# Swapping the stationary and the moving operand of a one-hot segment sum, so that the sums arrive transposed

### What is the reference?

```python
x_ij = jnp.concatenate([m_s, m_v, m_w, m_t], axis=1)      # messages of an edge
agg = jax.ops.segment_sum(x_ij, idx_i, num_segments=n)    # only the first 8*128 columns are used
S = agg[:, :2 * F] @ (W1_s / np.sqrt(2 * F))
V = jnp.einsum('nmi,mc->nci', agg[:, 2 * F:8 * F].reshape(n, 2 * F, 3), W1_v) / np.sqrt(2 * F)
S = shifted_softplus(S)
S = S @ (W2_s / np.sqrt(C))
V = jnp.einsum('nci,cd->ndi', V, W2_v) / np.sqrt(C)
```

### What was edited?

Message blocks of 128 x 128 become the stationary operand and the 125 one-hot columns stream, once for each of eight blocks; the loop over blocks is outside the loop over tiles. `summed` is incremented by the products of the last block. `acc` holds channels on partitions, and the mixing products read it. The transposes, their ScalarE copies, AT and the two semaphores between them are gone; the loads of the expert weights wait on `sv_psum` in their place.

```diff
+    SUM = 8 * NT
...
-                    sp.wait_ge(aT_psum, 2 * (e - 2))
+                    sp.wait_ge(sv_psum, min(NB, -(-(e - 2) * KD * OUT // SUM)))
...
-            def evac_sums(t):
-
-                act.wait_ge(aT_psum, t + 1)
-                if t >= 2:
-                    act.wait_ge(sv_psum, t - 1)
-                for b in range(2):
-                    last = a.activation(AT[:, t % 2, 4 * b:4 * b + 4, 0:NT],
-                                        PS[:, 4 * (t % 2) + b, 0:4 * NT].rearrange("p (k n) -> p k n", n=NT), ACT.Copy)
-                last.then_inc(aT_ready, 1)
...
-                dst_ap = acc[0:NT, ds(word, MSG)]
+                dst_ap = acc[:, ds(word, SUM)].rearrange("p (b n) -> p b n", b=2)
                 b = 2 * (q % PSS)
-                v.tensor_tensor(dst_ap, dst_ap, PS[0:NT, b:b + 2, :].rearrange("p b n -> p (b n)"), ALU.add)\
-                    .then_inc(flushed, 1)
+                v.tensor_tensor(dst_ap, dst_ap, PS[:, b:b + 2, 0:4 * NT], ALU.add).then_inc(flushed, 1)
...
-                for t in range(n):
-                    te.matmul(PS[0:NT, b, :], OH[:, q % OHS, t, 0:NT],
-                              GB[:, q % GBS, t, 1:5, :].rearrange("p k n -> p (k n)"),
-                              start=(t == 0), stop=(t == n - 1))
-                pe.wait_ge(b_ready, q + 1)
-                for t in range(n):
-                    te.matmul(PS[0:NT, b + 1, :], OH[:, q % OHS, t, 0:NT],
-                              MB[:, q % MBS, t, 0:4, :].rearrange("p k n -> p (k n)"),
-                              start=(t == 0), stop=(t == n - 1)).then_inc(summed, 1)
+                for k in range(8):
+                    if k == 4:
+                        pe.wait_ge(b_ready, q + 1)
+                    for t in range(n):
+                        part = GB[:, q % GBS, t, 1 + k, :] if k < 4 else MB[:, q % MBS, t, k - 4, :]
+                        last = te.matmul(PS[:, b + k // 4, k % 4 * NT:(k % 4 + 1) * NT], part, OH[:, q % OHS, t, 0:NT],
+                                         start=(t == 0), stop=(t == n - 1))
+                        if k == 7:
+                            last.then_inc(summed, 1)
...
-            def transpose_sums(t):
-                if t >= 2:
-                    pe.wait_ge(aT_ready, t - 1)
-                if t >= 8:
-                    pe.wait_ge(logit_read, t - 7)
-                for k in range(8):
-                    last = te.transpose(PS[:, 4 * (t % 2) + k // 4, (k % 4) * NT:(k % 4 + 1) * NT],
-                                        acc[0:NT, t * MSG + k * C:t * MSG + (k + 1) * C], idn)
-                last.then_inc(aT_psum, 1)
+            def sums_of(t, k, n):
+
+                return acc[:, t * SUM + k * NT:t * SUM + (k + n) * NT]
...
-                    te.matmul(PS[:, bank, 0:NT], w1s[:, k, :], AT[:, h, 7 * k, 0:NT], start=(k == 0), stop=(k == 1))
+                    te.matmul(PS[:, bank, 0:NT], w1s[:, k, :], sums_of(t, 7 * k, 1), start=(k == 0), stop=(k == 1))
...
             pe.wait_ge(flushed, GROUPS)
-            transpose_sums(0)
-            transpose_sums(1)
             first_mixing(0)
             for t in range(NODE_STEPS):
-                if t + 2 < NB:
-                    transpose_sums(t + 2)
```

More of the change, by code:

```diff
@@ L284, in gps_layer @@
         c4 = Late()
-        AT = c4(2 * 8 * P).rearrange("p (s k n) -> p s k n", s=2, k=8)
-        comb_t = AT.rearrange("p s k n -> p (s k n)")[:, 0:NB * NT].rearrange("p (t n) -> p t n", t=NB)
+        comb_t = c4(2 * 8 * P)[:, 0:NB * NT].rearrange("p (t n) -> p t n", t=NB)
         XS_at = c4.at
@@ L419, in gps_layer @@
         we_split_h, we_split_l = sem("expert_w_high_ready"), sem("expert_w_low_ready")
-        aT_psum, aT_ready = sem("sumsT_psum"), sem("sumsT_ready")
         sv_psum, s_abs, s_ln, s_ready, v1_ready = (sem("mixed_psum"), sem("s_abs"), sem("s_log"), sem("s_ready"),
@@ L1025, in _ @@
             act.wait_ge(summed, NCOL)
-            evac_sums(0)
             for t in range(NB + 3):
-                if t + 1 < NB:
-                    evac_sums(t + 1)
                 if t < NB:
@@ L1354, in group_offsets @@
                                                 tB[:, QUADS:GROUPS], ALU.is_ge, ALU.add))
-                step(v.tensor_scalar(goff[:, :], tB[:, 0:GROUPS], float(MSG), None, ALU.mult))
+                step(v.tensor_scalar(goff[:, :], tB[:, 0:GROUPS], float(SUM), None, ALU.mult))
             def zero_sums(n):
@@ L1463, in flush @@
             def flush(q):
-                word = dve.value_load(goff[0:1, q:q + 1], min_val=0, max_val=(NB - 1) * MSG)
+                word = dve.value_load(goff[0:1, q:q + 1], min_val=0, max_val=(NB - 1) * SUM)
                 dve.wait_ge(summed, tiles(q + 1))
@@ L1945, in sums @@
                     pe.wait_ge(flushed, q - PSS + 1)
-                for t in range(n):
-                    te.matmul(PS[0:NT, b, :], OH[:, q % OHS, t, 0:NT],
-                              GB[:, q % GBS, t, 1:5, :].rearrange("p k n -> p (k n)"),
-                              start=(t == 0), stop=(t == n - 1))
-                pe.wait_ge(b_ready, q + 1)
-                for t in range(n):
-                    te.matmul(PS[0:NT, b + 1, :], OH[:, q % OHS, t, 0:NT],
-                              MB[:, q % MBS, t, 0:4, :].rearrange("p k n -> p (k n)"),
-                              start=(t == 0), stop=(t == n - 1)).then_inc(summed, 1)
+                for k in range(8):
[7 more added lines that the diff above has]
+                            last.then_inc(summed, 1)
             for q in range(GROUPS):
                 sums(q)
-            def transpose_sums(t):
-                if t >= 2:
-                    pe.wait_ge(aT_ready, t - 1)
-                if t >= 8:
-                    pe.wait_ge(logit_read, t - 7)
-                for k in range(8):
-                    last = te.transpose(PS[:, 4 * (t % 2) + k // 4, (k % 4) * NT:(k % 4 + 1) * NT],
-                                        acc[0:NT, t * MSG + k * C:t * MSG + (k + 1) * C], idn)
-                last.then_inc(aT_psum, 1)
+            def sums_of(t, k, n):
+                return acc[:, t * SUM + k * NT:t * SUM + (k + n) * NT]
             def first_mixing(t):
-                h, bank = t % 2, 4 * (t % 2) + 2
-                pe.wait_ge(aT_ready, t + 1)
+                bank = 4 * (t % 2) + 2
                 if t >= 2:
@@ L1976, in first_mixing @@
                 for k in range(2):
-                    te.matmul(PS[:, bank, 0:NT], w1s[:, k, :], AT[:, h, 7 * k, 0:NT], start=(k == 0), stop=(k == 1))
+                    te.matmul(PS[:, bank, 0:NT], w1s[:, k, :], sums_of(t, 7 * k, 1), start=(k == 0), stop=(k == 1))
                 for k in range(2):
                     last = te.matmul(PS[:, bank, NT:4 * NT].rearrange("p (k n) -> p k n", n=NT), w1v[:, k, :],
-                                     AT[:, h, 4 - 3 * k:7 - 3 * k, 0:NT], start=(k == 0), stop=(k == 1))
+                                     sums_of(t, 4 - 3 * k, 3).rearrange("p (k n) -> p k n", n=NT), start=(k == 0),
+                                     stop=(k == 1))
                 last.then_inc(sv_psum, 1)
@@ L2003, in router_logits @@
                 pe.wait_ge(xT_copied, t + 1)
-                pe.wait_ge(aT_ready, min(t + 7, NB))
                 if t >= 2:
@@ L2015, in earlier_choices @@
                 pe.wait_ge(sel_ready, b + 1)
-                pe.wait_ge(aT_ready, NB)
                 if b >= 2:
```

### What does the profiler show before the change?

The page is one execution under the profiler, slowest core; times in us unless marked ns, Lnnn a source line. Parts: engine busy times, 40 slices in busy tenths (PEclk is TensorE's granted clock), DMA queues, the critical chain, the costliest instruction groups (busy, mean ns, idle before and its releaser), DMA issues.

```text
span 1409.2 us, 16285 instructions
## 1 busy us (share of the span) xinstructions
PE 1272.8 (90%) x4342; PEld 738.9 (52%) x4342; DVE 1126.9 (80%) x2085; ACT 812.9 (58%) x1777; POOL 911.7 (65%) x830
## 2 busy tenths in 40 slices
PE   3979999999999999699999999999999998876993
PEld 2547676676776675244444444444444433765871
DVE  6887778888787666689999999999999987467325
ACT  1456766667675662366666666666666654553330
POOL 6237777777676776668878888888888731152215
PEclk8879999999999999899999999999999999977995
DMA  9117766775689755978888888888888753534447
GB/s 256 44 43 282 288 237 264 292 266 202 247 326 365 275 204 209 347 265 295 298 285 301 292 297 300 292 299 300 301 299 297 250 178 92 183 135 164 158 127 222
DMA packets 104446, 344.50 MB, mean 244 GB/s; under 512 B 16424, under 2 KB 17340, under 8 KB 94372
## 3 DMA queue, kind: packets, MB, share of 16 engines
q0 software_dynamic: 58400, 192.18, 38.7%
q1 hardware_dynamic: 45956, 151.29, 29.3%
HBM read 216.61 MB, written 126.80 MB: 244 GB/s over the span
## 4 chain that ended last, share of the span: by engine, by line
PE 82%; DVE 6%; ACT 4%; issue 4%; POOL 2%; DMA 1%; DVEq 0%; POOLq 0%; ACTq 0%
PE PS L1947 21%; PE PS L1952 19%; PE PS L1883 15%; PE PS L2072 5%; PE PS L1820 2%; PE PS L1767 2%; PE PS L1757 2%; PE PS L1841 2%; PE PS L1829 2%; PE PS L1849 2%; ACT RR L972 1%; PE PS L1850 1%; POOL expert_inputs L775 1%; PE PS L1881 1%; PE PS L2091 1%
## 5 line engine op out<-in xcount | busy, mean ns | idle before, releaser
L742 POOL DMA_INDIRECT RR<-node_table,RR x332 | 468.2, 1410 | 148.2 <-issue 92.9
L972 ACT ACTIVATE RR<-RR 128x256 f32<-128x256 f32 x996 | 407.0, 494 | 236.8 <-PE PS L1952 197.5
L726 POOL DMA_INDIRECT edge_records<-RR x316 | 319.0, 1009 | 140.3 <-issue 62.1
L1947 PE MATMUL PS<-RR 128*125 128x512 f32 x664 | 307.3, 605 | 29.0 <-DVE RR L1451 12.4
L1952 PE MATMUL PS<-RR 128*125 128x512 f32 x664 | 299.3, 592 | 0.0
L1291 DVE TENSOR_TENSOR RR<-PS,RR 128x512 f32<-128x512 f32 x237 | 161.8, 688 | 91.4 <-PE PS L1883 90.2
L1947 PEld LDWEIGHTS PS<-RR 128*125 128x125 f32 x664 | 118.9, 189 | 211.3 <-issue 197.6
L1952 PEld LDWEIGHTS PS<-RR 128*125 128x125 f32 x664 | 124.7, 188 | 160.6 <-issue 160.6
L1883 PE MATMUL PS<-wf_high,h_high 128*128 128x512 f32 x316 | 148.8, 471 | 3.0 <-ACT RR L926 3.0
L1451 DVE TENSOR_TENSOR RR<-RR 128x1536 f32<-128x1536 f32 (+1 forms) x88 | 145.9, 1658 | 0.0
L1883 PE MATMUL PS<-wf_low,h_high 128*128 128x512 f32 x316 | 125.8, 398 | 0.0
(11 more groups left out here) (339 smaller groups left out, 1901.5 us busy)
## 6 DMA issues: line engine op xcount, KB each, us to landing
RR<-edge_records SPq DMA_DIRECT2D x78, 1040.0 KB, 5.1
expert_inputs<-RR SPq DMA_DIRECT2D x8, 2560.0 KB, 14.4
RR<-in_L_ffn_beta_w SPq DMA_DIRECT2D x8, 1024.0 KB, 10.4
expert_w_raw<-in_L_ffn_expert_w SPq DMA_DIRECT2D x8, 1024.0 KB, 7.1
expert_outputs<-RR SPq DMA_DIRECT2D x27, 256.0 KB, 2.0
edge_records<-RR POOLq DMA_INDIRECT x332, 3.8
RR<-node_table,RR POOLq DMA_INDIRECT x332, 4.4
RR<-edge_records SPq DMA_DIRECT2D x10, 520.0 KB, 3.8
```

Source lines behind the costliest of these rows:

```text
L726: g.indirect_dma_start(out=rec_dram, out_offset=place, in_=ST[:, j, :], in_offset=None).then_inc(scattered[c], 16)
L742: g.indirect_dma_start(out=GB[:, q % GBS, t, 1:5, :].rearrange("p k n -> p (k n)"), out_offset=None, in_=tab_dram, in_offset=bass.Indirect ...
L972: last = a.activation(MB[:, q % MBS, t, k:k + 5:4, :], GB[:, q % GBS, t, 0:k + 3:k + 2, :], ACT.Copy, scale=RB[:, q % RBS, t, 4 * C + k:4 ...
L1947: te.matmul(PS[0:NT, b, :], OH[:, q % OHS, t, 0:NT], GB[:, q % GBS, t, 1:5, :].rearrange("p k n -> p (k n)"), start=(t == 0), stop=(t == n ...
```

### How long did it take before?

| | before |
|---|---|
| median of 3 runs (lowest to highest) | 1409.74 us (1408.44 to 1411.64) |
| profiled execution, its own time | 1411.12 us |
| its span in the trace | 1409.2 us |
| PE busy | 1272.8 us (90%) |
| PE weight loads | 738.9 us (52%) |
| VectorE busy | 1126.9 us (80%) |
| ScalarE busy | 812.9 us (58%) |
| GpSimd busy | 911.7 us (65%) |
| sums, L1947 / L1952 busy | 307.3 / 299.3 us |
| chain that ended last | PE 82%, VectorE 6%, ScalarE 4%, issue 4% |

### What was expected?

The prediction took a slackless ring of TensorE, ScalarE and VectorE to bound the quad-group sums: 1409.7 + 72 (quad groups) + 3 (pair groups) - 11 (node stage) = 1474 us, range 1440 to 1500 us.

### Did it help?

The kernel now needs 6.7% more time.

The changed kernel took 1503.66 us (median of 9 runs, 1498.51 to 1512.18) against 1409.1 us before: a ratio of 1.0667, 95% interval 1.0646 to 1.0688. It is slower by 94.6 us. The direction was forecast; the size was not (1474 us, range 1440 to 1500 us). The profiled execution of the changed kernel has a span of 1497.8 us.

A forecast was written before the change was run, and what follows sets the result against it.

The forecast's parts named there:

- The ring of TensorE, ScalarE and VectorE over two groups: Quad-group sums: the three engines wait on each other without slack, 7.1 us a group, spanning two groups through two message-buffer slots.
- The release comes 1.9 us later: Quad-group sums: first tile of the second half reported at 2.8 us, not 0.86 us; +72 us, pair groups +3 us.
- Nothing was put down for TensorE's clock: Sums of quad and pair groups: the prediction has no term for a change of TensorE's clock.
- The matmul work hardly changes: Sums: sixteen passes of 0.11 us a tile take 1.8 us against 1.7 us for four; extra weight loads hide.
- The node stage gives back 11 us: Node stage: eight transposes a block, 0.85 us on the chain, and a first transpose and copy of about 2 us go.
- The forecast of +64 us: Whole kernel: +72 us quad groups, +3 us pair groups, -11 us node stage, from 1409.7 to 1474 us.
- dearer passes: Sums: a pass that costs more with its weight load would add some 10 to 25 us to the forecast.

### Why was the prediction right or wrong?

The main cause of the 94.6 us by which the change made the kernel slower is the late release of the message slot: ScalarE may refill a slot only after the sums have read a tile of it, and the changed order of the loops reports the first tile 2.2 us later. With the second half of each group ordered tile by tile and the slot so released early, the otherwise changed kernel took 1408.58 us in place of 1503.66 us. With the old products kept and only the release made late, the kernel took 1509.03 us in place of 1408.56 us.

**The ring of TensorE, ScalarE and VectorE over two groups has no slack: right.** VectorE's waits for ScalarE before its dot sum are short (1.5 us in 100 us) but come in half of the groups. ScalarE's own waits of up to 2.5 us looked like slack and were not: VectorE's next step was due the moment that ScalarE ended. The terms of a turn close to 14.22 us in the kernel before and to 16.38 us in the changed one.

**The release comes 1.9 us later, so 0.95 us a group, +72 us in the quad groups and +3 us in the pair groups: mechanism right, term too small by 10 us.** The turn grew by 2.16 us, 1.08 us a group. ScalarE starts 6.8 us into a turn where it started 4.6 us into it. The first half of a group had grown too (about 3.6 us against 3.5 us), and the term counted only the second half; there 26 passes of 0.112 us are 2.9 us and not 2.8 us. It also counted 76 quad groups of 78. The quad groups took 651.5 us where they took 559.3 us, which is 92 us more: some 81 us by the ring and 11 us by the clock (next step). The ten pair groups took 53.4 us in place of 45.7 us, 8 us more, of which some 3 us are the clock.

**Nothing was put down for TensorE's clock: this is the step that failed.** The prediction charged every turn at the full clock, without a reason. The clock record of the changed kernel has nine short stretches at 1.2 GHz inside the sums, seven in the quad and two in the pair groups, where the kernel before has none after its first microseconds of summing. Two neighbouring pairs of groups show the price, in the windows view of the changed kernel:

```profile
1074.00:1090.00 16.00, 14.54 (x128) 14.38 (x128) 13.46 (x21) 9.41 (x24) 10.32 (x9) 1.00 0.74 261
1090.00:1108.00 18.00, 16.16 (x128) 16.00 (x128) 13.83 (x21) 9.80 (x25) 10.09 (x9) 0.91 0.69 241
```

The turn that starts at 1090.60 us takes 18.0 us in place of 16.4 us. Nine times 1.6 us is 15 us. In the turns of the changed kernel in which the clock fell TensorE had just been idle for 1.8 to 2.4 us. Most of its turns with such a pause kept the full clock all the same, and so did all with a pause of 1.5 us (860 to 960 us: 90% busy, granted clock 1.00). The Trainium skill, TensorE: Matmul & The Clock Gate, section "What's actually happening", says that the throttled clock is the default and that activity lifts it. The runs agree in kind: in the three kernels with an early release (the kernel before, the same with short products, and the changed kernel with its second half tile by tile) TensorE is busy for 98% or more of 660 to 1060 us, and none has such a stretch between 610 us and the end of its sums. In the three with a late one it is busy for 87 to 90% of that time, and their sums have 9 to 19. But the pair groups of the kernel before, with TensorE busy for 83% (1160 to 1180 us) and pauses of 1.3 to 1.8 us, kept the full clock. No run changed the idle time without changing the ring, so that the idle time is what lowers the clock is inferred, and what decides in which turn it falls stays open.

**The matmul work hardly changes: right, though not quite free.** The prediction took 0.11 us a pass, 1.8 us a tile against 1.7 us. With the early release TensorE ran gapless at 0.1126 us a pass, and all sums took 610.8 us against 605.0 us. So the change earns nothing even then: TensorE has become the limit of the quad groups, and the 6 us lost there take back most of what the node stage gains. Cutting the old products in four cost 5 us in the whole kernel.

**The node stage gives back 11 us: right in kind, 8 us in size.** The eight transposes of a block are gone from the chain of waits of the changed kernel, in which one block now reads (L1977 are transposes of a later stage, L1954 and L1956 the mixing products):

```profile
1309.29 0.65 PE PS L1977 x4
1309.93 0.45 PE PS L1954 x4
1310.38 1.28 PE PS L1956 x4
```

A step takes 4.5 us (the next begins at 1313.79 us) where it took 5.35 us (steps of the kernel before begin at 1226.07 and 1231.42 us). The first transposes and copy had taken 2.3 us (1194.67 to 1196.96 us), and the transposes of only six further steps stand on the chain of the kernel before, with 5.9 us together (one of them at half the clock); the forecast had counted 0.85 us for each of ten blocks. From the first node instruction to the end it is 214.5 us before and 206.3 us after.

**The sum.** The ring costs 81 us in the quad and some 4 us in the pair groups, and the clock 15 us; this makes the 99.9 us that the sums lost. The node stage returns 8 us and the stretch ahead of the sums happened to be 3 us shorter: 88.6 us between the two profiled spans. The forecast of +64 us had 10 us too little for the ring, nothing for the 15 us of the clock, and 3 us too much gain in the node stage. The range of 1440 to 1500 us allowed 10 to 25 us for dearer passes, but nothing for a clock that falls once TensorE has gaps, and so its upper end was 4 us short.

### What carries over to other kernels?

When loops around a product are reordered, look at when its operands are given back, not only at how long it takes. A release that was on the first tile of a double-buffered slot and moves to the last block adds its delay, divided by the number of slots, to every group, if the ring through the other engines has no slack. Such a ring is found by adding its terms round (start to release, the producer's time, the consumer's time) and comparing with the period. Here short waits in every second group were the sign that it was closed, although one engine showed idle times of 2 us. And once the fullest engine is TensorE, allow for its clock: gaps of about 2 us in 16 us came with another 15 to 31 us of loss here.

### What did the runs show of the hardware?

- Float32 passes of 125 columns, each with a new 128 x 128 weight load, ran gapless at 0.1126 us; passes of 128 columns, each with a 128 x 125 load, at 0.109 us. More columns took less time with the narrower weights. The Trainium skill, TensorE: Matmul & The Clock Gate, section "LDWEIGHTS (loading the stationary operand)", puts a weight load, in nanoseconds, at its number of columns divided by 1.2, by which 128 columns are 107 ns and 125 are 104 ns (an estimate from that page). The order of the two agrees with the measured one.
- TensorE's clock fell to 1.2 GHz for short stretches, each of which cost the ring about 1.6 us, although the engine was busy for 87 to 90% of the time and never idle for more than 2.4 us. It did not fall between 610 us and the end of the sums in the kernels that kept it busy for 98% or more of the quad groups.
- The spread of a kernel's times followed this clock. The kernel before with short products in the changed order took 1508 to 1526 us at mean clocks of 0.947 to 0.937, while the kernel before stayed within 1406 to 1412 us at 0.956 to 0.957.
